# A residual chain of four conditioned layers on one core: two small products spread over four column tiles

**Profile.** How to read it: one execution, slowest core, us unless ns; L and a number is a source line. 1 busy time by engine, 2 the same in 40 slices (tenths; PEclk the granted TensorE clock), 3 DMA queues, 4 the chain that set the end, 5 groups by cost and what they waited for, 6 DMA issues and landing times.

```text
span 357.6 us, 14862 instructions
## 1 busy us (share of the span) xinstructions
PE 343.8 (96%) x5714; PEld 268.9 (75%) x5714; DVE 287.2 (80%) x458; ACT 263.3 (74%) x566; POOL 256.3 (72%) x289
## 2 busy tenths in 40 slices
PE   3999989999999999999999999999999999997996
PEld 3565767778878888888888788888887888886663
DVE  0579888978888898888888888988888888887852
ACT  1834876877787787788777877877887778785861
POOL 6645598878777788777887877787778887852310
PEclk9999999999999999999999999999999999999999
DMA  7984456355666665646465666565555657334312
GB/s 215 338 310 134 156 188 188 115 157 194 201 187 183 195 185 164 204 134 219 163 183 187 189 198 192 172 207 179 163 163 159 206 172 209 111 99 125 117 53 88
DMA packets 45640, 62.60 MB, mean 175 GB/s; under 512 B 6892, under 2 KB 24042, under 8 KB 45578
## 3 DMA queue, kind: packets, MB, share of 16 engines
q1 hardware_dynamic: 40298, 50.23, 46.4%
q10 hardware_dynamic: 5280, 11.49, 8.6%
HBM read 36.41 MB, written 16.89 MB: 149 GB/s over the span
## 4 chain that ended last, share of the span: by engine, by line
PE 86%; DVE 5%; issue 3%; DMA 2%; POOL 2%; ACT 1%; SPq 0%; DVEq 0%; POOLq 0%
PE ps_k L436 16%; PE ps_k L493 15%; PE ps L424 14%; PE ps_g L461 9%; PE ps_g L448 8%; PE ps_f L403 8%; PE ps_h L382 7%; PE ps_g L470 4%; PE ps_g L411 2%; PE ps_h L387 1%; DMA bc<-rows_dram 1%; DMA cols<-columns 1%; DVE su L1100 1%; PE ps_h L303 1%; DVE ct L1062 1%
## 5 line engine op out<-in xcount | busy, mean ns | idle before, releaser
L854 POOL TENSOR_TENSOR su<-su,sinv 128x512 f32<-128x512 f32 x32 | 33.6, 1049 | 44.4 <-DVE sinv L1089 44.3
L436 PE MATMUL ps_k<-wk,x 128*128 128x256 f32 x256 | 63.7, 392 | 0.4 <-POOL x L842 0.3
L700 ACT ACTIVATE y<-ps,cols,pa 128x256 f32<-128x256 f32 x64 | 32.7, 561 | 39.7 <-PE ps L424 39.6
L424 PE MATMUL ps<-x,w 128*128 128x256 f32 x256 | 60.7, 380 | 0.0
L493 PE MATMUL ps_k<-su,wo 128*128 128x256 f32 x244 | 58.2, 380 | 0.1
L842 POOL TENSOR_TENSOR x<-x,yc 128x512 f32<-128x512 f32 x32 | 41.0, 1282 | 23.9 <-DVE yc L1048 23.9
L436 PEld LDWEIGHTS ps_k<-wk,x 128*128 128x128 f32 x256 | 46.0, 189 | 9.2 <-issue 1.5
L493 PEld LDWEIGHTS ps_k<-su,wo 128*128 128x128 f32 x244 | 46.0, 190 | 7.5 <-issue 0.9
L424 PEld LDWEIGHTS ps<-x,w 128*128 128x128 f32 x256 | 46.3, 190 | 6.1 <-issue 1.0
L448 PE MATMUL ps_g<-bk,km 128*32 128x64 f32 x2048 | 44.4, 220 | 0.4 <-issue 0.4
L708 ACT ACTIVATE am<-pt,pair 128x512 f32<-128x512 f32 x64 | 42.5, 715 | 1.3 <-DVE pt L1094 1.2
(11 more groups left out here) (124 smaller groups left out, 694.8 us busy)
## 6 DMA issues: line engine op xcount, KB each, us to landing
bc<-rows_dram SPq DMA_DIRECT2D x30, 448.0 KB, 4.4
xin<-xT SPq DMA_DIRECT2D x32, 256.0 KB, 2.9
v_dram<-vt SPq DMA_DIRECT2D x32, 256.0 KB, 2.2
bv<-v_dram SPq DMA_DIRECT2D x128, 64.0 KB, 2.2
bk<-ct SPq DMA_DIRECT2D x126, 64.0 KB
outT<-su ACTq DMA_DIRECT2D x27, 256.0 KB, 3.5
su<-wdec ACTq DMA_DIRECT2D x7, 480.0 KB, 5.1
outT<-su SPq DMA_DIRECT2D x4, 256.0 KB, 3.2
```

What stands on the lines that cost most here:

```text
L424: mm = pe.matmul(ps_1[:, o * S:(o + 1) * S], w1[:, c, o * P:(o + 1) * P], x1[:, c * S:(c + 1) * S], start=(c == 0), stop=(c == C - 1), ski ...
L436: mm = pe.matmul(ps_k[:, a * D:(a + 1) * D], x2[:, slot, c * S + a * P:c * S + (a + 1) * P], wk[:, par, c, :], start=(c == 0), stop=(c == ...
```

**Starting point.**

| | before |
|---|---|
| time, median of 3 | 359.7 us |
| profiled execution: its own time, its span | 359.43 us, 357.6 us |
| PE busy | 343.8 us (96%), 5714 matmul instructions |
| DVE busy | 287.2 us (80%) |
| ACT busy | 263.3 us (74%) |
| POOL busy | 256.3 us (72%) |
| chain that ended last | PE 86%, DVE 5%, issue 3%, DMA 2%, POOL 2%, ACT 1% |
| granted TensorE clock, mean | 0.998 |

**Reference program.**

```python
# L0: down to 64, relu, up to 256; weights scaled and shifted per batch element
w_down = down_project * dg + db;  w_up = up_project * ug + ub
x = x + (relu(x @ w_down) @ w_up + x)
# L1: modulated linear 256x256, clipped
x = x + clip((x * style) @ weight.T * dcoefs + bias, -256, 256)
# L2: q = k = v = kx; attention between the 16 heads of one token; output projection
kx = modulated_linear(x); A = softmax(kx_h . kx_j / 4); x = x + modulated_linear(A @ kx)
# L3: decoder, rank K = 30; U comes from the conditioning vector
U = (mu @ W_dec + b_dec).reshape(B, 257, 30)
x = x + ((x @ U[:, :256]) + U[:, 256]) @ V      # equal to the reference's form
```

**Modification.** Where both products run (elements 6 and on), down's tokens 0 to 191 go to column tiles 0 and 1, its tokens 192 to 255 to column tiles 2 and 3; the decoder's first product puts tokens 0 to 127 on column tile 2 and tokens 128 to 255 on column tile 3, a copy of its bias row being loaded and computed for rows 96 to 125 too. Each column tile thus gets 192 + 192 or 128 + 128 + 64 + 64 columns in place of 256 + 256. For elements 0 to 4 down is split 128/128; for element 5 it is not split. The relu and the decoder's take-over become two instructions each, and VectorE waits for the first of the two relus (`hid_low`). The second layer's product `l1(4)` of step 0 moves ahead of `turn(0)`, the second half of the decoder's weights ahead of `out_proj(0)`. In `up_and_l3_out` the waits for the decoder's part come behind up's first matmul. In the tail the scores of element 30, with the output projection of 28, come ahead of the decoder product of 27, with VectorE's and ScalarE's orders to match.

```diff
+        LAST_Q = slice(HID + 32, HID + 32 + K)
+        TOP, BOTTOM = slice(0, HID), slice(HID, P)
+        def split(b):
+            if isinstance(b, int) and b < 6:
+                return S if b == 5 else P
+            return S - HID
...
+            def down_part(b, par, c, rows, tokens):
+                for n in range(HID // 32):
+                    mm = pe.matmul(ps_h[rows.start + 32 * n:rows.start + 32 * n + 32, tokens], wd[:, c, 32 * n:32 * n + 32],
+                                   xin[:, par, c * S + tokens.start:c * S + tokens.stop],
+                                   start=(c == 0), stop=(c == C - 1), skip_group_check=True)
+                return mm
+            def l3_part(b3, slot, c):
+                for n, rows in enumerate((LOW, LAST_Q)):
+                    mm = pe.matmul(ps_h[rows, 0:P], pb[:, slot, PB_U + c * K:PB_U + (c + 1) * K],
+                                   x3[:, slot, c * S + n * P:c * S + (n + 1) * P],
+                                   start=(c == 0), stop=(c == C - 1), skip_group_check=True)
+                if c == C - 1:
+                    mm.then_inc(r_done, 1)
...
+                at = split(b)
+                if has(b):
+                    down_part(b, par, 0, TOP, slice(0, at))
                 for c in range(C):
                     if last and c == 1:
                         after(pe, x3_ready, b3)
-                    if has(b):
-                        for n in range(HID // 32):
-                            mm = pe.matmul(ps_h[32 * n:32 * n + 32, 0:S], wd[:, c, 32 * n:32 * n + 32], xin[:, par, c * S:(c + 1) * S],
-                                           start=(c == 0), stop=(c == C - 1), skip_group_check=True)
-                        if c == C - 1:
-                            mm.then_inc(down_done, 1)
                     if has(b3):
-                        mm = pe.matmul(ps_h[LOW, 0:S], pb[:, slot, PB_U + c * K:PB_U + (c + 1) * K], x3[:, slot, c * S:(c + 1) * S],
-                                       start=(c == 0), stop=(c == C - 1), skip_group_check=True)
-                        if c == C - 1:
-                            mm.then_inc(r_done, 1)
+                        l3_part(b3, slot, c)
+                if has(b):
+                    mm = down_part(b, par, 1, TOP, slice(0, at))
+                    if at < S:
+                        for c in range(C):
+                            mm = down_part(b, par, c, BOTTOM, slice(at, S))
+                    mm.then_inc(down_done, 1)
...
-                if has(b3):
-                    after(pe, rr_ready, b3)
-                    after(pe, xo_ready, b3 - 1)
                 for c in range(C):
...
                     if has(b3):
                         last = isinstance(b3, int) and b3 == B - 1
+                        if c == 0:
+                            after(pe, rr_ready, b3)
+                            after(pe, xo_ready, b3 - 1)
...
+                if i == 0:
+                    l1(i + 4)
                 if has(i):
                     turn(i)
-                if has(i + 4):
+                if i == 0:
+                    decoder(1)
+                    decoder_last()
+                if has(i + 4) and i > 0:
                     l1(i + 4)
                 if i < B - 4:
                     out_proj(i, j % 2)
-                if i == 0:
-                    after(pe, on_ready, 0)
-                    decoder(1)
-                    decoder_last()
...
-            l3_in(B - 5)
             scores(B - 2, (B - 2) % 2)
             out_proj(B - 4, (B - 4) % 2)
+            l3_in(B - 5)
...
-                act.activation(hid[:, :], ps_h[0:HID, 0:S], ACT.Relu).then_inc(hid_ready, 1)
+                at = split(b)
+                if at < S:
+                    act.activation(hid[:, at:S], ps_h[BOTTOM, at:S], ACT.Relu).then_inc(hid_low, 1)
+                act.activation(hid[:, 0:at], ps_h[TOP, 0:at], ACT.Relu).then_inc(hid_ready, 1)
...
-                act.activation(rr[LOW, :], ps_h[LOW, 0:S], ACT.Identity, bias=pb[LOW, par, PB_ULAST:PB_ULAST + 1]).then_inc(rr_ready, 1)
+                for n, rows in enumerate((LOW, LAST_Q)):
+                    ins = act.activation(rr[LOW, n * P:(n + 1) * P], ps_h[rows, 0:P], ACT.Identity, bias=pb[rows, par, PB_ULAST:PB_ULAST + 1])
+                ins.then_inc(rr_ready, 1)
...
-            r(B - 5, (B - 5) % 2)
             mask_keys(B - 1)
             exp(B - 2)
+            r(B - 5, (B - 5) % 2)
...
-                dve.tensor_scalar(rr[LOW, :], ps_h[LOW, 0:S], pb[LOW, par, PB_ULAST:PB_ULAST + 1], None, ALU.add).then_inc(rr_ready, 1)
+                if has(b + 6):
+                    dve.wait_ge(hid_low, b + 6)
+                for n, rows in enumerate((LOW, LAST_Q)):
+                    ins = dve.tensor_scalar(rr[LOW, n * P:(n + 1) * P], ps_h[rows, 0:P], pb[rows, par, PB_ULAST:PB_ULAST + 1], None, ALU.add)
+                ins.then_inc(rr_ready, 1)
...
             softmax_max(B - 2)
             softmax_shift(B - 2)
+            turn_values(B - 1, (B - 1) % 2)
             softmax_sum(B - 2)
```

More of the change, by code:

```diff
@@ L154, in build @@
         down_done, up_done, l1_done, key_done = sem("down_done"), sem("up_done"), sem("l1_done"), sem("key_done")
+        hid_low = sem("hid_low")
         hid_ready, x1_ready, y1_ready, yc_ready, x2_ready = (
@@ L182, in quarters_count @@
             return (b - slot) * (8 * NQ) + 16 * NQ
-        N_SMALL = 7
+        N_SMALL = 8
         SU_STY, SU_STY2, SU_VARK, SU_ROWS, SU_VAR1, SU_DEMOD1, SU_PAIR, SU_VARO, SU_DEMODO, SU_LAST = 1, 2, 3, 7, 8, 13, 16, 17, 22, 23
@@ L226, in _ @@
             small = [(dpj[:, :, :], dproj), (upj[:, :], uproj), (kbr[:, :], kb.to_broadcast([P, D])),
-                     (bds[:, :, :], bdec), (bdl[LOW, :], bdec_last), (vms[LOW, :], vmat), (idn[:, :], ident)]
+                     (bds[:, :, :], bdec), (bdl[LOW, :], bdec_last), (bdl[LAST_Q, :], bdec_last), (vms[LOW, :], vmat), (idn[:, :], ident)]
             assert len(small) == N_SMALL
@@ L355, in decoder_last @@
             def decoder_last():
-                pe.matmul(ps_h[LOW, 0:B], wds[:, D * K:(D + 1) * K], cond[:, :], start=True, stop=True,
-                          skip_group_check=True).then_inc(su_pe, 1)
+                for rows in (LOW, LAST_Q):
+                    mm = pe.matmul(ps_h[rows, 0:B], wds[:, D * K:(D + 1) * K], cond[:, :], start=True, stop=True,
+                                   skip_group_check=True)
+                mm.then_inc(su_pe, 1)
             def last_row(b):
                 return min(b, B - 1) if isinstance(b, int) else b
+            def down_part(b, par, c, rows, tokens):
[11 more added lines that the diff above has]
+                    mm.then_inc(r_done, 1)
             def down_and_l3_in(b, par, b3, slot):
@@ L1011, in decoder_last @@
                 dve.wait_ge(su_pe, SP_LAST)
-                setup(dve.tensor_scalar(pb_all[LOW, :, PB_ULAST], ps_h[LOW, 0:B], bdl[LOW, 0:1], None, ALU.add))
+                for rows in (LOW, LAST_Q):
+                    ins = dve.tensor_scalar(pb_all[rows, :, PB_ULAST], ps_h[rows, 0:B], bdl[rows, 0:1], None, ALU.add)
+                setup(ins)
                 assert count[0] == SU_LAST
@@ L1177, in step @@
                     turn_keys(i + 3, (j + 1) % 2)
-                    turn_values(i + 3, (j + 1) % 2)
+                    if not (isinstance(i, int) and i == B - 4):
+                        turn_values(i + 3, (j + 1) % 2)
             steps(dve, step)
```

**Effect.** Change in run time: +2.0%.

The changed kernel takes 366.5 us (median of 4 runs, 365.55 to 367.01) where the kernel before takes 359.5 us beside it: a ratio of 1.0197, 95% interval 1.0175 to 1.0219. It is 7 us slower; 7.4 us faster was forecast. Ratios here leave out the few executions that took over 1.5% longer than the fastest of the same kernel; medians keep them. Its profiled execution took 366.22 us with a span of 364.4 us.

The account below looks back on a forecast made before the run. TensorE was taken to bound the kernel (96% busy, 86% of the chain). Full steps 4.0 us, tail products 1.2, tail hole 1.2 and filling steps with step 0 about 1 summed to 7.4 us: 352.3 us, range 349.3 to 356.8.

Parts of the forecast that it names:

- The narrow products take 0.67 us in place of 0.89, and more, shorter instructions cost nothing: Full step, TensorE: 384 columns instead of 512 on the fullest tile, 0.22 us less; nothing charged for more, shorter instructions.
- About 0.1 us is lost at the decoder's second product: Full step: VectorE's take-over, waiting for down and the first relu, ends at about 1.75; its reader could start at 1.68.
- forecast gain of 0.12 to 0.2 us per step: Each full step: net gain after the take-over's loss; over 26 steps 3 to 5 us, say 4.0.
- The strongest way to end slower is this chain in every step, at about 361 us: Every step: the relu wait makes `rr` and softmax 0.4 us late, 0.2 us net, 26 times; slower given 0.05.
- The tail gains 1.2 us from narrower products and 1.2 us by filling the hole: Tail: decoder products of 0.98 us halve, 1.2 us; scores and projection mostly fill element 27's 1.92 us hole, 1.2 us.
- The filling steps and step 0 save about 1 us: Start of the kernel, filling steps and step 0: a saving of about 1 us.
- four gains: Full steps 4.0 us, narrower tail products 1.2, filled tail hole 1.2, filling steps and step 0 about 1; sum 7.4.

**Why the prediction was wrong.**

The main cause of the slowdown: in every full step the decoder's take-over on VectorE (its first product's result from PSUM to `rr`) became late. It now stands behind down's last matmul and ScalarE's first relu, and is two instructions. Its result was ready 2.03 us after the narrow products began, where the product that reads it could start at 1.69, and TensorE lost 0.40 us to gain 0.22. A step went from 9.81 to 10.00 us. Over the 27 steps from the second on the profile shows 4.07 of the 6.8 us by which the span grew. With the lower part of down in another PSUM bank and no wait on the relu, and all else as changed, VectorE started 0.53 us earlier, `rr` was ready ahead of its reader though it still took two instructions and 0.72 us, the step was 9.63 us, the 27 steps 7.2 us shorter than in the changed kernel, and the kernel took 360.7 us in place of 366.5. Most of the rest of the 6.8 us is 2.22 us in the tail, behind a fall of the clock.

Point by point, as the prediction put it:

- "The narrow products take 0.67 us in place of 0.89, and more, shorter instructions cost nothing": right, 0.67 measured.
- "About 0.1 us is lost at the decoder's second product": this is the step that failed, by size, and it turned the forecast gain of 0.12 to 0.2 us per step into a loss of 0.19. The mechanism was named, three terms were too small. The first relu ended 1.18 us after the start of the products, not at 1.13, VectorE started 0.13 us after that, a hand-over that the sum left out, and the two take-over instructions ran 0.72 us, not 0.6, since they do not overlap, for which the sum had given no row: 2.03 in place of 1.75. The reader was forecast at 1.68 and stood at 1.69, so the loss was taken as 0.1 and is 0.34 to 0.40. The sign of the whole change hung on a difference of two estimates with 0.07 us between them.
- "The strongest way to end slower is this chain in every step, at about 361 us": the right mechanism, with 0.2 us net per step forecast and 0.19 measured, given too small a chance (0.05), and too low a time. It assumed that the tail and the filling steps would still gain.
- "The tail gains 1.2 us from narrower products and 1.2 us by filling the hole": neither came. In the last part, from the transposes of element 28 to the end, the changed kernel took 33.73 us in place of 31.51. The scores of the last element stand behind the transfer of its keys, which is issued only when VectorE has turned them, 3.1 us after that part begins in both kernels. TensorE ran through the work put forward and then stood still for 2.96 us in one piece, where it had been 1.92 elsewhere, and its granted clock fell to 1.2 GHz for some 7 us behind it. That is not the same in every execution: the same program of the tail had a wait of only 1.03 us in the profile of the kernel with the filling steps put back, with a fall of the clock behind it too, and a tail of 31.45 us. The old order does not keep the clock up either. It stayed up in one profile of a changed kernel with the old order, which had a tail of 31.05 us, and fell in two others. In all, and the last 10 us left aside, it fell in the tail in five of six profiles of kernels with the new products and in neither of the two with the old ones. So that part of the loss is a fall of the clock whose cause is not isolated. The 31.05 us are 0.46 under the kernel before, in place of the 1.2 forecast for the narrower products: each of the last decoder products took 0.61 to 0.63 us in place of 1.02 to 1.05, but ScalarE's take-over behind it 0.73 in place of 0.47. With only the order changed the kernel took 360.8 us, 1.3 above the kernel before beside it but within the interval.
- "The filling steps and step 0 save about 1 us", a term without a working: they saved nothing. The changed kernel reached the transposes of element 1 at 60.73 us, the kernel before at 60.22 and, in another execution of the same program, at 60.66. In a filling step the relu stands behind the second layer's y on ScalarE (in the changed kernel y ends at 21.85 and the relus run 21.88 to 22.44, while down had ended by 21.1), so a shorter down mainly lengthens TensorE's idle time, and the second relu adds 0.2 us. In three of four profiles of kernels whose filling steps have down split over four column tiles the clock fell to 1.2 GHz between 22 and 28 us, and the same point came at 62.19 to 63.33 us; in both profiles with those steps put back to two column tiles it stayed up (61.14 and 61.20 us). It did not fall there in the profile of the changed kernel itself, so how often it does in that kernel is not known. With the filling steps put back the changed kernel took 364.7 us, 1.8 less, but its profile had the gain in the tail, so what the split costs there is open.

The chance of 0.91 for faster rested on adding four gains. For the tail and the filling steps it was not worked out which engine or transfer ends the wait once TensorE's own work is shorter or moved.

The Trainium skill (TensorEngine Tiling (Array Packing), section "PSUM Bottleneck") says that tiling speeds up TensorE but not the evacuation of PSUM, which may then be the bottleneck. The trace agrees: 0.22 us were gained in the products, and the two instructions that empty the bank took 0.24 us more than the one before (0.72 against 0.48). That alone cost nothing, though: without the wait on the relu the same 0.72 us ended ahead of the reader. The Trainium skill (TensorE: Matmul & The Clock Gate, section "What's actually happening") says that the slow clock is the default and that activity releases it. The falls here follow stretches in which TensorE was idle, which agrees; yet 2.51 us of idle time passed without one in the kernel in which only the tail's order was changed.

What stays open: why the fastest variants, with steps of 9.63 us, gain nearly nothing in the median. Falls of the clock and longer single steps, some with unexplained stops of TensorE of 0.35 to 0.53 us, are seen to take part of it, but their causes were not isolated.

**What to carry to other kernels.**

Spreading a product over more column tiles spreads its result over more partition groups, and here each group was fetched by an instruction of its own, one of them ordered against the other engine that reads the bank there. Sum that chain up to the reader before counting TensorE's gain, with the hand-over between the engines in it. If two engines' reads must be ordered only because they share a bank, move one of them to a bank that is free at that time; here that took 0.37 us off a step. Work put ahead of a wait for a transfer shortens that wait only if the transfer starts early enough: the same order of work left 2.96, 2.59 and 1.03 us of it in three profiles. And where executions of one kernel differ by several microseconds, as here, look in which part of the profile a gain lies before putting it down to an edit: with only the filling steps put back, it lay in the tail.

**What the runs showed of the hardware.**

- Twelve short matmuls of the program (192, 128 and 64 columns) on four column tiles took 0.67 us where six of 256 columns on three tiles took 0.89: the ratio is 0.75, that of the columns on the fullest tile (384 to 512), with nothing lost to the doubled number.
- A VectorE take-over from PSUM of 30 x 256 took 0.48 us; cut in two of 30 x 128 it took 0.35 each and 0.72 together, so back to back they did not overlap. On ScalarE 64 x 256 took 0.38 us, and 64 x 64 and 64 x 192 together 0.57 us, with their gap.
- The granted clock fell behind idle stretches of very different kinds: 2.96 us in one piece in the tail, but also 0.8 us ahead of `up` in a filling step. Behind 2.51 us in another kernel it did not. Within one kernel it differed between executions, and the time with it (with down's lower part in its own bank and the old tail 355.9 us at a mean clock of 0.998, 359 to 362 us at 0.99). It is not the whole of it: with the filling steps put back as well, three executions at 0.998 took 358.1 to 359.3 us.
